# Adding the last batch's combined bias early on GpSimd, the projection behind it on VectorE

**Profiler page.** How to read it: one execution, slowest core, us unless ns; L and a number is a source line. 1 busy time by engine, 2 the same in 40 slices (tenths; PEclk the granted TensorE clock), 3 DMA queues, 4 the chain that set the end, 5 groups by cost and what they waited for, 6 DMA issues and landing times.

```text
span 204.3 us, 3800 instructions
## 1 busy us (share of the span) xinstructions
PE 181.5 (89%) x1441; PEld 127.7 (63%) x1441; DVE 132.6 (65%) x394; ACT 76.5 (37%) x166; POOL 86.6 (42%) x127
## 2 busy tenths in 40 slices
PE   4798889999998998899999999998788988979970
PEld 4674235566487965566889999994343836355860
DVE  0788787969356487776962311336877696964794
ACT  2221635363613355342203355224028525345340
POOL 4074689160606600000077777870000682456570
PEclk9999999999999999999999999999999999999999
DMA  5999999941010310000012211577600000000014
GB/s 130 397 405 429 410 419 343 308 138 51 6 51 0 106 13 2 3 0 0 3 41 58 55 52 39 55 226 183 235 2 0 0 3 0 0 0 5 0 51 154
DMA packets 17441, 22.34 MB, mean 109 GB/s; under 512 B 3696, under 2 KB 13424, under 8 KB 16912
## 3 DMA queue, kind: packets, MB, share of 16 engines
q1 hardware_dynamic: 15408, 19.68, 27.3%
q0 software_dynamic: 1440, 1.62, 4.3%
q10 hardware_dynamic: 576, 0.81, 1.2%
HBM read 16.01 MB, written 6.09 MB: 108 GB/s over the span
## 4 chain that ended last, share of the span: by engine, by line
PE 58%; DVE 22%; DMA 8%; POOL 4%; issue 3%; ACT 1%; SPq 1%; DVEq 0%; ACTq 0%
PE bank L1452 5%; PE bank L534 5%; PE bank L574 4%; PE bank L636 4%; PE bank L1594 4%; PE bank L1584 4%; DVE m_max L827 4%; PE bank L1511 3%; PE bank L627 3%; DMA ctx_rows<-in_ctx 3%; PE bank L591 3%; DMA probs<-y 3%; PE bank L504 3%; PE bank L1420 3%; PE bank L620 2%
## 5 line engine op out<-in xcount | busy, mean ns | idle before, releaser
L926 POOL TENSOR_SCALAR ln_v<-moments 128x4 f32<-128x4 f32 x10 | 1.9, 195 | 59.8 <-DVE moments L888 59.7
L1002 POOL DMA_INDIRECT probs<-dispatch_rows,slot_token x12 | 11.6, 965 | 34.2 <-DVE slot_token L1303 30.8
L827 DVE TENSOR_REDUCE m_max<-bank 128x16 f32<-128x512 f32 x24 | 15.4, 685 | 9.1 <-PE bank L550 9.1
L534 PE MATMUL bank<-xn_t,w_att 128*128 128x512 f32 x32 | 16.7, 636 | 1.8 <-ACT xn_t L730 1.5
L1016 POOL DMA_INDIRECT y<-xn_t,slot_token x12 | 15.3, 1272 | 4.2 <-issue 2.4
L778 ACT ACTIVATE probs<-bank 128x512 f32<-128x512 f32 x24 | 13.0, 593 | 5.6 <-PE bank L581 5.6
L730 ACT ACTIVATE xn_t<-bank 128x512 f32<-128x512 f32 x16 | 9.5, 594 | 14.4 <-PE bank L504 14.4
L574 PE MATMUL bank<-q_t,k_bd 32*128 32x512 f32 (+1 forms) x48 | 13.8, 640 | 0.0
L1439 PE MATMUL bank<-xn_t,w_up 128*128 128x512 f32 x24 | 13.2, 631 | 0.0
L1452 PE MATMUL bank<-w_down,x_add 128*128 128x128 f32 x64 | 12.7, 280 | 0.0
L1452 PE MATMUL bank<-w_down,mid_one 128*128 128x128 f32 x64 | 12.4, 275 | 0.0
(11 more groups left out here) (175 smaller groups left out, 442.9 us busy)
## 6 DMA issues: line engine op xcount, KB each, us to landing
y<-zero SPq DMA_DIRECT2D x3, 1024.0 KB, 26.2
w2t<-in_w2t SPq DMA_DIRECT2D x1, 2048.0 KB, 12.9
w<-in_w SPq DMA_DIRECT2D x1, 2048.0 KB, 17.4
w_down<-in_w_down SPq DMA_DIRECT2D x1, 1536.0 KB, 23.9
x_in<-in_x SPq DMA_DIRECT2D x4, 256.0 KB, 6.8
dispatch_rows<-xn SPq DMA_DIRECT2D x4, 256.0 KB, 2.4
xn<-y SPq DMA_DIRECT2D x1, 1024.0 KB
probs<-y SPq DMA_DIRECT2D x4, 256.0 KB, 4.0
```

The lines of the kernel that those rows point to most:

```text
L534: return nc.tensor.matmul(dst[:, :], w_att[L.a][:, (W_Q, W_QS)[i], :], rhs, start=True, stop=True)
L827: nc.vector.tensor_reduce(m_max[:, i * per:(i + 1) * per, 0:L.heads], ring[u % 3][:, :].rearrange("p (j h k) -> p j h k", j=per, h=L.heads ...
L1002: P_.indirect_dma_start(rows[:, e * HALVES + h, :], None, dispatch, bass.IndirectOffsetOnAxis(ap=slot_token[:, c:c + 1].bitcast(U32), axis ...
```

**Starting point.**

| what | value |
|---|---|
| time, median of 3 runs (lowest to highest) | 205.25 us (204.53 to 206.37) |
| the profiled execution: its own time, its span | 206.08 us, 204.3 us |
| busy share of the span: PE, DVE, POOL, ACT | 89%, 65%, 42%, 37% |
| chain of work that ended last: PE, DVE, DMA, POOL | 58%, 22%, 8%, 4% |
| GpSimd between its bias sums (L1046) and its next work | nothing from 169.95 to 175.89 us |
| VectorE's closing sums (L1394) | 199.41 to 201.57 us |
| TensorE's last products (L1659) | 198.18 to 199.34 us |

**Task.**

```python
x = x + _L0_xattn_ref(_layernorm(x), ctx_1024, ...)
x = x + _L0_ffn_ref(_layernorm(x), ...)
x = x + _L1_xattn_ref(_layernorm(x), ctx_1024, Wq, Wkv, Wout)   # ends in: out @ Wout.T
x = x + _L1_ffn_ref(_layernorm(x), W1, b1, W2, b2)

def _L1_ffn_ref(x, W1, b1, W2, b2):
    xg = x.reshape(8, 256, 128)
    h1 = jnp.einsum('gmh,goh->gmo', xg, W1) + b1[:, None, :]
    h2 = jnp.einsum('gmo,gho->gmh', h1, W2) + b2[:, None, :]
    return h2.reshape(x.shape)
```

**Patch.** GpSimd adds c21 of batch 3 to x_in (attention 2's input) instead of to x_mid, right behind the sums that complete c21. VectorE adds the projection in sum_bank to that, in one more operation between the closing sums of batches 2 and 3. `x3c_ready` counts the early sum first, so the other waits on it are one higher. GpSimd's closing sum of batch 1 waits for the first of VectorE's closing sums.

```diff
--- before.py
+++ after.py
@@ -1028,9 +1028,9 @@
             for b in range(2, B):
                 pool_normalise(pool, chain, x_in, 2, b)
 
-            def add_bias(b):
+            def add_bias(b, x):
                 P_.tensor_tensor(x_add[:, TPB * b:TPB * (b + 1), :].rearrange("p (g t) d -> p g t d", t=TPG),
-                                 x_mid[:, TPB * b:TPB * (b + 1), :].rearrange("p (g t) d -> p g t d", t=TPG),
+                                 x[:, TPB * b:TPB * (b + 1), :].rearrange("p (g t) d -> p g t d", t=TPG),
                                  c21[:, 2 * b:2 * b + 2, :][:, :, None, :].to_broadcast([P, 2, TPG, D]),
                                  ALU.add).then_inc(x3c_ready, 1)
 
@@ -1038,7 +1038,7 @@
             def final(b):
                 span = slice(TPB * b, TPB * (b + 1))
                 pool.wait_ge(fin_copied, b + 1)
-                pool.wait_ge(x3c_ready, b + 1)
+                pool.wait_ge(x3c_ready, b + 2)
                 P_.tensor_tensor(xn[:, span, :], xn[:, span, :], x_add[:, span, :], ALU.add).then_inc(fin_pool, 1)
 
             pool.wait_ge(c21_copied, 2)
@@ -1046,16 +1046,16 @@
                 chain.step(P_.tensor_tensor(c21[:, 4 * half:4 * half + 4, :], c21[:, 4 * half:4 * half + 4, :],
                                             b2b[:, 4 * half:4 * half + 4, :], ALU.add))
             chain.settle()
+            add_bias(B - 1, x_in)
             for b in range(2):
                 pool_normalise(pool, chain, x_mid, 3, b)
-                add_bias(b)
+                add_bias(b, x_mid)
             pool.wait_ge(moments_ready[3], B - 1)
             pool.wait_ge(xn_psum[2], B - 1)
             pool_centre(x_mid, slice(TPB * (B - 2), TPB * (B - 1))).then_inc(xn_pool[3], 1)
-            add_bias(B - 2)
+            add_bias(B - 2, x_mid)
             final(0)
-            pool.wait_ge(xn_dve[3], TPB)
-            add_bias(B - 1)
+            pool.wait_ge(fin_ready, 1)
             final(1)
 
 
@@ -1384,7 +1384,14 @@
                                 ALU.subtract).then_inc(xn_dve[3], 1)
             dve_refine(dve, chain, 3, B - 2, 2)
             for b in (B - 2, B - 1):
-                dve.wait_ge(x3c_ready, b + 1)
+                if b == B - 1:
+                    dve.wait_ge(x3c_ready, 1)
+                    span = slice(TPB * b, TPB * (b + 1))
+                    chain.step(V.tensor_tensor(x_add[:, span, :].rearrange("p j d -> p (j d)"), sum_bank[:, :],
+                                               x_add[:, span, :].rearrange("p j d -> p (j d)"), ALU.add))
+                    chain.settle()
+                else:
+                    dve.wait_ge(x3c_ready, b + 2)
                 dve.wait_ge(fin_psum, b + 1)
                 for j in range(TPB):
                     t = TPB * b + j
```

**Forecast.** The prediction took VectorE to bound the end, after batch 3's statistics: 2.0 us freed minus 0.75 us for the added operation, about 1.2 us less, so 205.25 becomes 204.0 us, range 203.1 to 205.1.

**After the run.** The edit hardly moved the run time (-0.45%).

| | before | changed |
|---|---|---|
| time, median of 20 runs each (lowest to highest) | 205.53 us (204.10 to 208.05) | 204.51 us (203.31 to 205.22) |
| ratio to before, 95% interval | | 0.9955 (0.9934 to 0.9975) |
| profiled execution: its own time, its span | 206.08, 204.3 us | 203.71, 201.9 us |

A forecast was written before the change was run, and what follows sets the result against it.

The forecast's parts named there:

- the tail: Stretch from VectorE's last sum to the kernel's end; the forecast sum charged no change there, only its rival lengthened it by 0.5 us.
- two operations of VectorE on 128x8 elements: Third and fourth rstd refinement operations after batch 3's statistics: from 1.18 and 1.19 us to some 0.2 us each, freeing about 2.0 us.
- one more operation on VectorE: Between the closing sums of batches 2 and 3: a 512-column addition of a PSUM bank to SBUF, charged 0.75 us with settling wait.
- The early bias: Batch 3's bias in GpSimd's gap from 169.95 to 175.89 us, claimed without two-operand VectorE work from SBUF; no cost charged.
- TensorE's last products: At the kernel's end: finished at 199.34 us, before the second half of batch 3's sums would ask for them; no cost charged.
- the sum: Forecast's net at the kernel's end: 2.0 - 0.75, about 1.2 us less, taking 205.25 to 204.0 us.
- its rival: At the end: closing sums held 1.26 us, three stores crowding adds 0.5 us, giving 205.8 us; no chance of its own given.
- The other half of that rival: VectorE's closing sums, with x_add and rstd from SBUF, held by batch 1's GpSimd sum (1.26 us), eating the gain.

**Why the prediction was right.**

Forecast were 204.0 us, 1.2 us less than before; measured were 204.51 us, a ratio of 0.9955, 0.9 us less with an interval of 0.5 to 1.4 us. In one profiled execution of each, from the mean subtraction of batch 3 to the end, it is 1.03 us less (8.38 to 7.35 us). The measured time lies 0.5 us above the forecast: 0.28 us of that is the start, which was 205.25 us from 3 runs and is 205.53 us from 20, and the rest is about what the tail cost, below. The interval of the times does not tell 1.2 us from 1.0; the traces, one of each kernel, put it at 1.0.

- The main cause of the measured gain is that two operations of VectorE on 128x8 elements (the third and fourth of those that refine rstd), with all their tensors in SBUF, are no longer held by GpSimd additions beside them. They took 1.18 and 1.19 us before and 0.17 us each now, together 2.03 us; forecast was about 2.0 us. That it is GpSimd's instruction that sets their length was shown by halving the width of the two additions, with VectorE's refinement as it was: the two operations fell to 0.64 and 0.65 us, beside additions of 0.72 us. With only one of the two additions taken away, the operation beside the other still took 1.19 us. The Trainium skill, page "SBUF — State Buffer", section "Who interferes with whom", says that a VectorE instruction with two SBUF inputs contends with a GpSimd instruction that reads SBUF, because the two engines share a pair of ports that is an exclusive lock, and that the order of issue decides which of them blocks. The traces agree in what they can show: the held ones began 0.09 to 0.11 us behind GpSimd's instruction and ended 0.02 to 0.03 us behind it. That these ports are the reason no run here shows.
- The step that one more operation on VectorE, with one operand in PSUM, costs 0.75 us was right: 0.68 us for the operation, and 0.72 us for the whole closing stretch (from the first closing sum to the last 2.16 us before, 2.88 us now, 196.01 to 198.89). The added operation ran beside a GpSimd addition and was not held: it took 0.68 us too in the run that had no GpSimd instruction beside it.
- The early bias was taken to be free, since GpSimd was idle there. It was: the stretch that holds it took 28.91 us before and 28.92 us with it. The forecast said that VectorE has no two-operand work from SBUF in that gap, which is not quite so: one such operation of 0.19 us (L835) lies in it, at 173.31 us. It did not matter, as in the changed kernel the bias ended at 169.93 us and this operation began at 171.95 us.
- That TensorE's last products would not hold the second half of batch 3's sums was right: they ended at 197.97 us, and the four sums of batch 3 took 1.13 us, as long as those of batch 2.
- Mis-sized was the tail, from VectorE's last sum to the end, which the sum kept as it was. VectorE was done 1.31 us sooner, but some 0.3 us came back, because the three last stores became one block: batch 1's sum, now late on GpSimd, held up the store of batch 2, which was ready 0.57 us earlier. With the stores in the order 0, 2, 1, 3 the tail fell from 3.01 to 2.75 us, against 2.73 us before. The prediction had this crowding of three stores only in its rival, which ended slower than before, at 0.5 us.
- The other half of that rival, that VectorE's closing sums would be held by batch 1's sum on GpSimd beside them, did not happen: the four sums of batch 2 took 1.13 us with it beside the last two of them, and the four of batch 3 took 1.13 us without it. Each has one tensor in PSUM and one in SBUF, beside a column of factors from SBUF.

By the traces, the two parts of the change are worth more together than alone. The moved closing sum by itself, without the early bias, freed 1.02 us on VectorE and moved the time by nothing (ratio 1.0011, 0.9981 to 1.0040), because batch 1's store then came so late that the three stores took up all of it. The early bias by itself, with the closing sum in its old place, gave 0.30 us in the trace (8.38 to 8.08 us); its measured ratio, 0.9963 (0.9937 to 0.9989), agrees with that but is too wide to tell it from the whole change. Only with the bias out of the way do both refinement operations run free, and the closing sum come early enough that its store costs some 0.3 us and not 1.0.

The rest of the difference between the two profiled spans (2.4 us against 1.03) was there before the change acts: GpSimd's bias sums, the last work before the early bias, began 1.38 us apart. What scatters there stays open.

**What to carry to other kernels.**

When a tiny operation takes as long as a big one on another engine and ends with it, look for a resource that both need, and price the fix by the operation's length where nothing runs beside it. A held instruction is freed by moving either side in time. Operations with one operand in PSUM were not held here beside the same additions, so moving an operand to PSUM is worth a try; no run here freed a held one in that way. Before booking a gain at the end of a kernel, put the stores behind it in their order of issue: a store that becomes ready late, in front of others on the same queue, takes the gain back.

**What the runs showed of the hardware.**

A small operation is held until the long one beside it is over: on 128x8 elements, one of 0.17 us alone took 1.18 us beside a GpSimd addition of 1.26 us. The same is seen elsewhere in the kernel before: an operation of VectorE on 128x32 with two operands in SBUF took 1.01 us beside GpSimd and 0.19 us with nothing of GpSimd beside it.

```profile
164.89 1.04 POOL L938 TENSOR_TENSOR xn<-x_in,moments 128x512 f32<-128x512 f32 x1
164.96 1.01 DVE L835 TENSOR_TENSOR m_hl<-m_max,m_hl 128x32 bf16<-128x32 f32 x1
...
173.31 0.19 DVE L835 TENSOR_TENSOR m_hl<-m_max,m_hl 128x32 bf16<-128x32 f32 x1
```

The changed kernel still has this hold (1.01 us at 163.59 us); whether its removal would shorten the kernel was not tried. It goes both ways: in the kernel before, a GpSimd operation on 128x4 that took 0.22 us elsewhere took 0.76 us where a VectorE addition with both operands in SBUF (176.93 us, 0.69 us long) had begun 0.01 us before it:

```profile
176.93 0.69 DVE L818 TENSOR_TENSOR q_t<-q_ab 128x512 f32<-128x512 f32 x1
176.94 0.76 POOL L932 TENSOR_SCALAR ln_a<-ln_a 128x4 f32<-128x4 f32 x1
```

Three stores of 256 KB in one block end the program 4.19 and 4.21 us after the first of them was ready, in two kernels; a last store that runs alone does so in 2.71 to 2.75 us, in four. By the difference of some 1.47 us, an estimate for what each of the two stores that queue behind the first adds is 0.73 us; the block of three itself was busy for about 2.2 us.
